# A rebuilt front, scales from exponent bits, and later keys in an attention and expert kernel on one core

## The chip, the cores and the metric

The kernel runs on one core of one Trainium2 chip. The time is the device time of one launch in microseconds; lower is better. The kernel before took 339.72 us, the median of three runs (338.96 to 340.51).

## The reference

The input x holds 8 batches of 256 rows of 128 values; ctx holds 8 batches of 64 rows of 64 values.

```
x = x + attention(layernorm(x), ctx)     # 16 heads of 8, q/k/v/out projections with biases
x = x + ffn(layernorm(x))                # both layernorms: (x - mean) / sqrt(var + 1e-5)
ffn(h) = sum over 8 experts e of  (silu(h @ Wg[e]) * (h @ Wu[e])) @ Wd[e]
# Wg, Wu: 8 x 128 x 512;  Wd: 8 x 512 x 128;  float32 throughout
```

Every row goes through all eight experts, so the expert products are the bulk of the work.

## The kernel before, in words

Precision comes from pairs of float16 parts: an operand is scaled by a power of two, cast to a high part, and the rest is cast as a low part. A product is then three matmuls: high by high, low weight by high, high weight by low. The scales of the expert weights are found at run time from the weights' square sums, by cutting the exponent out of a float32 (shift right, shift left), multiplying and taking a reciprocal.

The rows are worked in four chunks of two batches (512 rows). **The expert loop** has 32 units a chunk, 8 experts by 4 blocks of 128 hidden columns, and 4 more half-width units at the very end. In unit i TensorE (PE) does gate and up (six matmuls of 512 columns, function `gate_up`) and the down product of unit i-3 (three more, `down`). ScalarE (ACT) takes the silu or tanh of the gate (`gate`) and casts the hidden tile's high part (`high`), VectorE (DVE) multiplies (`hidden`), GpSimd (POOL) makes the low part (`low`, L427). In chunk 0 ACT and DVE also cast the weights: `weight_high` (L550) and `weight_low` (L785), one pair of a 128x512 tile in three of four units, for the next expert.

**Attention** of a chunk is cut into 22 steps (0 to 21) for each batch and laid into the units of the chunk before: `pieces` and `OFF` give at which unit step 0 of each batch stands; `scores` and the row maxima are steps 0 to 3, the exponentials steps 9 to 12, the value product 15, the projection 17, the second layernorm's roots (POOL, `root2`) 18, its rows (ACT, `rows2`) 19, and the transposed, cast rows 21. Batches 2 and 3 lie in chunk 0, at units 3 and 8 of it. Query and key operands of batches 2 and up are copied to their places by DMAs of SyncE's queue (`query_operands`, `key_operands`). The keys of batches 4 to 7 are made in two halves: `keys(1)` and `keys(2)` on PE at units 5 and 7 and `key_parts(1)`, `key_parts(2)` (L718, L720) on DVE at units 6 and 8.

**The front** is all that comes ahead of unit 0: loads, and the attention of batches 0 and 1 in float32, interleaved by hand. It has: transposes of ctx and of the normed rows; `scores(b, r)` for four groups r of heads; DVE's row maxima (L742); their transpose (`maxima_T`) and ACT's copy of it into the operands (`shift_rows`, L518); `shifted(b, r)`, the same scores transposed with the maximum subtracted; ACT's exponentials (L532); `values` (a half with the values and a half with ones, which gives the sums of the softmax); DVE's reciprocal of the sums (L758) and the product (L760); `project`; the residual (L766); the second layernorm's statistics (L773, L776), POOL's roots (L365), the normed rows (ACT L541, DVE L878), their transposes (`rows2_T`, L1064), and the high and low casts (L547, L780). "Bound steps" are the square sums of ctx and the attention weights (ACT, L464), which three small float32 matmuls add over the partitions (L1118 to L1120) and DVE turns into scales. The expert weights' square sums come from gram matmuls (`weight_gram`, L1071, eight of 128 columns for each pair of experts and matrix) for gate and up and from ACT (L491) for down.

All orders are written out by hand: each engine's queue is in program order, and semaphores hold the dependences. POOL makes the operands of batches 2 and 3 (`key_operand`, L352) before its first `low`. The waits are of this form (`scores` in the loop, `gate_up`):

```
if b == CB: pe.wait_ge(s_fac, 1)
pe.wait_ge(s_qop, 192 * (b // CB))          # the copied query operands
...
if i >= 2: pe.wait_ge(s_h, i - 1)           # the up half of unit i: hidden tile of unit i-2
```

## Time and profile before

| what | us |
|---|---|
| median of the runs | 339.72 |
| the profiled execution | 339.85 |
| its span | 338.0 |
| PE busy | 321.6 (95%) |
| ACT busy | 238.6 (71%) |
| DVE busy | 225.8 (67%) |
| POOL busy | 194.3 (57%) |

The span goes from the first to the last instruction of the profiled execution; 1.85 us of its time lie around it. A matmul of 512 columns is shown with about 0.38 us though the next one starts 0.22 us after it: its end is modelled, so it is the starts that show PE's pace.

### The profile page before, as it was taken

Reading aid. Unit: us, or ns where it says so; the run is one execution under the profiler, and the core shown is the slowest. Engines: PE = TensorE matmul, PEld = TensorE weight load, DVE = VectorE, ACT = ScalarE, POOL = GpSimd, SP = SyncE. Lnnn points to the kernel's source line nnn. Section 1 sums busy time; section 2 is a strip of 40 time slices with the busy share of each in tenths; the row PEclk is TensorE's granted clock in tenths of the full one; section 3 lists DMA queues with packets and bytes.
Section 4 is the critical chain, followed back from the end, with each engine's and each line's share of the span. In section 5 each row is a group of like instructions: output and inputs, shape, how many; then the busy total and the mean of one; then the engine's idle time right before and its main releaser. Section 6 shows DMA issues by size and latency. Waiting matters only on the chain.

```text
span 338.0 us, 5459 instructions
## 1 busy us (share of the span) xinstructions
PE 321.6 (95%) x1838; PEld 167.0 (49%) x1838; DVE 225.8 (67%) x402; ACT 238.6 (71%) x439; POOL 194.3 (57%) x219
## 2 busy tenths in 40 slices
PE   7899779998999999999999999999999999999995
PEld 7677434444454345554544444454545444444464
DVE  6977898978877656666859678877664443343334
ACT  4878586699867766697855766787865765665664
POOL 6251387564754774776456764554565765556563
PEclk9979999999999999999999999999999999999999
DMA  3993100000001000000001000000000000000000
GB/s 107 351 354 110 40 8 2 0 0 2 2 11 30 19 2 8 23 3 0 2 13 44 4 3 31 0 3 0 2 1 3 0 0 31 2 0 0 4 0 31
DMA packets 14880, 10.51 MB, mean 31 GB/s; under 512 B 3842, under 2 KB 12804, under 8 KB 14852
## 3 DMA queue, kind: packets, MB, share of 16 engines
q1 hardware_dynamic: 14194, 10.13, 10.0%
q8 instruction: 14, 0.23, 0.3%
q10 hardware_dynamic: 658, 0.04, 0.1%
q14 instruction: 14, 0.11, 0.1%
HBM read 7.74 MB, written 1.05 MB: 26 GB/s over the span
## 4 chain that ended last, share of the span: by engine, by line
PE 70%; DVE 11%; ACT 8%; issue 6%; POOL 4%; POOLq 0%; DVEq 0%; ACTq 0%
PE ps L1175 19%; PE ps L1172 19%; PE ps L1169 19%; PE ps L1051 3%; PE ps L1042 2%; POOL hl L427 2%; ACT hh L613 2%; PE ps L1028 2%; DVE nmax L742 2%; DVE h L903 2%; DVE w L785 2%; PE ps L982 1%; DVE r_sum L758 1%; ACT w L550 1%; POOL rstd L365 1%
## 5 line engine op out<-in xcount | busy, mean ns | idle before, releaser
L427 POOL TENSOR_TENSOR hl<-h,hh 128x512 f16<-128x512 f32 (+1 forms) x131 | 149.3, 1143 | 112.3 <-ACT hh L613 112.1
L903 DVE SCALAR_TENSOR_TENSOR h<-ps,fac,sg 128x512 f32<-128x512 f32 (+1 forms) x81 | 58.4, 722 | 62.4 <-ACT sg L604 61.6
L1172 PE MATMUL ps<-xh,w 128*128 128x512 f16 (+1 forms) x264 | 98.4, 373 | 1.3 <-DVE w L785 1.2
L1169 PE MATMUL ps<-xh,w 128*128 128x512 f16 (+1 forms) x264 | 98.4, 373 | 0.9 <-ACT xh L547 0.5
L1175 PE MATMUL ps<-xl,w 128*128 128x512 f16 (+1 forms) x264 | 98.4, 373 | 0.0
L604 ACT ACTIVATE sg<-ps,fac 128x512 f32<-128x512 f32 (+1 forms) x81 | 53.8, 664 | 44.6 <-PE ps L1175 44.5
L613 ACT CAST hh<-h 128x512 f16<-128x512 f32 (+1 forms) x132 | 79.0, 598 | 4.3 <-DVE h L903 2.8
L1175 PE MATMUL ps<-hl,w 128*128 128x512 f16 (+1 forms) x132 | 49.2, 373 | 1.7 <-POOL hl L427 1.7
L906 DVE SCALAR_TENSOR_TENSOR gated<-sg,ps 128x512 f32<-128x512 f32 x51 | 34.9, 684 | 22.1 <-ACT sg L606 21.6
L1172 PE MATMUL ps<-hh,w 128*128 128x512 f16 (+1 forms) x132 | 49.1, 372 | 0.3 <-DVE w L785 0.3
L1169 PE MATMUL ps<-hh,w 128*128 128x512 f16 (+1 forms) x132 | 49.2, 373 | 0.1
L606 ACT ACTIVATE sg<-ps,fac 128x512 f32<-128x512 f32 x51 | 35.1, 688 | 13.3 <-PE ps L1175 12.0
L1172 PEld LDWEIGHTS ps<-xh,w 128*128 128x128 f16 x264 | 25.8, 98 | 32.4 <-DVE w L785 4.2
L1169 PEld LDWEIGHTS ps<-xh,w 128*128 128x128 f16 x264 | 25.8, 98 | 31.8 <-DVE h L903 1.8
L1175 PEld LDWEIGHTS ps<-xl,w 128*128 128x128 f16 x264 | 25.8, 98 | 28.9 <-DVE xl L780 0.3
L910 DVE SCALAR_TENSOR_TENSOR h<-ps,gated 128x512 f32<-128x512 f32 x51 | 35.3, 691 | 5.3
L785 DVE SCALAR_TENSOR_TENSOR w<-w,wscale 128x512 f16<-128x512 f32 x24 | 23.9, 997 | 8.9 <-ACT w L550 8.9
L534 ACT ACTIVATE prob<-ps,steps 128x512 f32<-128x512 f32 x24 | 16.5, 689 | 7.9 <-PE ps L1042 7.9
L1175 PEld LDWEIGHTS ps<-hl,w 128*128 128x128 f16 x132 | 12.8, 97 | 18.1 <-POOL hl L427 3.7
L742 DVE TENSOR_REDUCE nmax<-ps 128x8 f32<-128x512 f32 (+1 forms) x28 | 21.0, 757 | 0.3 <-PE ps L1028 0.2
L550 ACT ACTIVATE w<-w,wscale 128x512 f16<-128x512 f32 x24 | 17.2, 722 | 1.6 <-DVE wscale L854 1.6
L1172 PEld LDWEIGHTS ps<-hh,w 128*128 128x128 f16 x132 | 12.9, 98 | 9.4 <-issue 0.7
(164 smaller groups left out, 321.1 us busy)
## 6 DMA issues: line engine op xcount, KB each, us to landing
w<-in_L_ffn_Wg SPq DMA_DIRECT2D x4, 512.0 KB, 7.9
w<-in_L_ffn_Wu SPq DMA_DIRECT2D x4, 512.0 KB, 8.5
w<-in_L_ffn_Wd SPq DMA_DIRECT2D x4, 512.0 KB, 9.2
x_sb<-in_x SPq DMA_DIRECT2D x3, 256.0 KB, 9.2
q_op<-q_hi SPq DMA_DIRECT2D x24, 32.0 KB, 1.9
out_rows<-y_sb SPq DMA_DIRECT2D x3, 256.0 KB, 2.1
q_op<-q_lo SPq DMA_DIRECT2D x12, 32.0 KB, 1.9
k_op<-k_rows SPq DMA_DIRECT2D x24, 8.0 KB
```

The lines of the kernel that those rows point to most:

```text
L427: pool.tensor_tensor(hl[i % 4][:, cols], h32[:, i % 4, cols], hh[i % 4][:, cols], ALU.subtract).then_inc(s_hl, 1)
L604: nc.scalar.activation(sg[i % 2][:, cols], ps[:, u % 2, cols], ACT.Silu, scale=fac[:, 7:8]).then_inc(s_sg, 1)
L606: nc.scalar.activation(sg[i % 2][:, :], ps[:, u % 2, :], ACT.Tanh, scale=fac[:, 0:1]).then_inc(s_sg, 1)
L613: nc.scalar.copy(hh[i % 4][:, cols], h32[:, i % 4, cols]).then_inc(s_hh, 1)
L742: nc.vector.tensor_reduce(nmax[:, :, r0:r1, :].rearrange("p t r j -> p r t j"), ps[:, bank:bank + n, :].rearrange("p r (t j k) -> p r t j ...
L785: nc.vector.scalar_tensor_tensor(out=w16[:, 3 + m, e, :], in0=w32[:, m, e, :], scalar=wscale[:, m:m + 1], in1=w16[:, m, e, :], op0=ALU.mul ...
L903: nc.vector.scalar_tensor_tensor(out=h32[:, i % 4, cols], in0=ps[:, 2 + u % 2, cols], scalar=fac[:, 1:2], in1=sg[i % 2][:, cols], op0=ALU. ...
L906: nc.vector.scalar_tensor_tensor(out=gated[i % 2][:, :], in0=sg[i % 2][:, :], scalar=1.0, in1=ps[:, u % 2, :], op0=ALU.add, op1=ALU.mult). ...
L910: nc.vector.scalar_tensor_tensor(out=h32[:, i % 4, :], in0=ps[:, 2 + u % 2, :], scalar=H_SCALE, in1=gated[i % 2][:, :], op0=ALU.mult, op1= ...
L1169: nc.tensor.matmul(dst, w16[:, m, e, cols], hi, start=start, stop=False)
L1172: nc.tensor.matmul(dst, w16[:, 3 + m, e, cols], hi, start=False, stop=False)
L1175: return nc.tensor.matmul(dst, w16[:, m, e, cols], lo, start=False, stop=stop)
```

## The change

- **Loads.** The value weight moves to SyncE's queue; the down weights of experts 0 to 3 come first of theirs, those of experts 4 to 7 last of all weights.
- **POOL.** The clears come together at the start; the clear of the float16 key rows moves behind batch 1's key operands. POOL norms batch 1's rows (DVE before) and chunk 1's rows (ACT before), two of these ahead of the scales and two behind `root2(0)`. It adds the bound sums, and `add_bo(0)` also waits for batch 1's maxima. The key operands of batches 2 and 3 move from ahead of the loop into units 1, 2 and 5, 6.
- **ACT.** Squares for the bounds move behind the values' copy; the down square sums move by one place or more, the last ones behind the exponentials. In units: the cast of down tile 0 moves from unit 1 to unit 0, the copy of the values of batches 2 and 3 from unit 3 to 4. `first_weight_high` casts the first 128 columns of gate and up ahead of the other 384; chunk 1's query cast (`query_high(1)`) comes behind these.
- **DVE.** The sums' reciprocal of batches 0 and 1 has a matmul group of its own (`first_sums`), apart from the values' (`first_values`). The weights' scales come from one chain for all three matrices: an exponent cut and one integer operation (a constant minus the bits) in place of multiply, reciprocal, multiply. The diagonals of the grams take one operation each. `first_weight_low` as on ACT. The first key parts move behind unit 0's hidden tile.
- **PE.** One bound matmul in place of three, behind `shifted(0, 1)`; gram groups stand between the steps; the sum of down squares is four matmuls of one column; `keys(0)` and `queries(1)` stand last ahead of unit 0.
- **Loop.** Batches 2 and 3 start at units 4 and 9. `keys(1)` with `key_parts(1)` stand at unit 16, `keys(2)` with `key_parts(2)` at unit 22.

The diff, cut to its core:

```diff
-        SH0_BANK = ((6, 0, 6, 0), (1, 2, 1, 2))
-        KEY_BANK = SH_BANK
-        GRAM_BANK = 5
+        SH0_BANK = ((0, 7, 0, 7), (1, 2, 3, 1))
+        ONES0_BANK, SQ_BANK, GRAM_BANK = 0, 5, 6
+        KEY_BANK = (SC_BANK, SH_BANK, SC_BANK)
...
-        OFF = ((3, 8),) + ((1, 7),) * (NC - 1)
+        OFF = ((4, 9),) + ((1, 7),) * (NC - 1)
...
+            sp.dma_start(wv_sb[0:DC, :], Wv).then_inc(s_wv, 16)
+            weights(0, (2, 0, 1))
+            weights(2, (2, 0, 1))
             rows(1)
             sp.dma_start(wo_sb[:, :], Wo).then_inc(s_wo, 16)
             sp.dma_start(bo_sb[:, :], bo.partition_broadcast(P)).then_inc(s_bo, 16)
             for e in range(4, E, 2):
-                weights(e)
+                weights(e, (0, 1))
+            for e in range(4, E, 2):
+                weights(e, (2,))
...
-            pool.memset(k_rows16[96:P, :, :, :], A_TOP).then_inc(s_krow, 1)
+            pool.wait_ge(s_krow, 1)
+            pool.memset(v32[:, :, :, :], 0.0).then_inc(s_vz, 1)
+            pool.memset(nmax_parts[:, :, :, :], 0.0).then_inc(s_np, 1)
+            pool.memset(v_ones_all2[:, :], 0.0).then_inc(s_vone, 1)
+            for j in range(2):
+                for a in range(2):
+                    pool.wait_ge(s_vone, 2 * j + a + 1)
+                    pool.memset(v_ones_all2[LK * j:LK * j + LK, 32 * a + DH * j:32 * a + DH * j + DH], 1.0).then_inc(s_vone, 1)
...
+                    pool.wait_ge(s_xn0, T)
+                    pool.wait_ge(s_nml, CB)
+                pool.wait_ge(s_xn, 4 * c + T)
...
+            def first_norm_rows(b):
+                pool.wait_ge(s_rstd, b + 1)
+                for t in range(T * b, T * b + T):
+                    pool.tensor_scalar(xn[:, t, :], x_sb[:, t, :], mv[:, t, 0:1], rstd[:, t:t + 1], ALU.subtract, ALU.mult).then_inc(s_xn, 1)
...
+            first_norm_rows(1)
             pool.wait_ge(s_mask, 2)
             pool.wait_ge(s_kl0, 1)
             pool.wait_ge(s_kop[0], J)
             for h in range(2):
                 key_operand(1, h)
+            pool.wait_ge(s_kop[1], 2)
+            pool.memset(k_rows16[96:P, :, :, :], A_TOP).then_inc(s_krow, 1)
+            pool.wait_ge(s_krow, 2)
+            pool.wait_ge(s_sq, 4)
+            pool.tensor_tensor(sums[:, 3:4], sums[:, 3:4], sums[:, 4:5], ALU.add).then_inc(s_sums, 1)
+            pool.tensor_scalar(sums[:, 0:1], sums[:, 0:1], 1.0 / P, None, ALU.add).then_inc(s_sums, 1)
             add_bo(0)
+            root(4, 8, 3)
+            for t in range(2):
+                norm_rows(1, t)
             scales()
-            root(4, 8, 3)
-            second_shift()
             root2(0)
+            for t in range(2, 4):
+                norm_rows(1, t)
             root2(1)
-            pool.wait_ge(s_kl, 1)
...
+                    if c == 0 and k in (1, 2):
+                        pool.wait_ge(s_kl, 1)
+                        key_operand(2, k - 1)
+                    if c == 0 and k in (5, 6):
+                        key_operand(3, k - 5)
...
             act.wait_ge(s_table, 1)
             nc.scalar.activation(silu_c[:, :], half_c[:, :], ACT.Silu).then_inc(s_table, 1)
-            for t in range(4):
-                second_rows(t)
+            act.wait_ge(s_o_ps, 1)
+            down_squares(1, prob[:, 0:2, :])
+            down_squares(2, prob[:, 2:4, :])
             rows2(0)
-            act.wait_ge(s_o_ps, 1)
-            down_squares(2, prob[:, 0:2, :])
+            act.wait_ge(s_wsq, 2)
+            down_squares(3, prob[:, 0:2, :])
+            rows_high(0)
             rows_T(1)
-            down_squares(3, prob[:, 2:4, :])
+            rows_high(1)
+            act.wait_ge(s_ws, 1)
+            for m in range(2):
+                first_weight_high(m, slice(0, P), s_wh0)
+            for m in range(2):
+                first_weight_high(m, slice(P, F), s_wh)
             act.wait_ge(s_scaled, 3)
             query_high(1)
-            rows_high(0)
-            act.wait_ge(s_ws, 1)
-            weight_high(0, 0)
-            rows_high(1)
-            weight_high(1, 0)
...
+                    if i == 0:
+                        weight_high(2, 0)
...
+            norm_stats(4, 8, s_x[2])
+            first_sums_inverse(0)
+            first_norm_out(0)
+            bounds_squared()
             bounds()
-            norm_stats(4, 8, s_x[2])
-            norm_out(0)
...
+            def down_norm():
+                dve.wait_ge(s_wb_ps, 1)
+                nc.vector.tensor_scalar(wnorm[:, 2:3], ps[:, SQ_BANK, 0:1], 1e-24, 1e24, ALU.max, ALU.min).then_inc(s_wm1, 1)
+
+            def weight_scales():
+
+                dve.wait_ge(s_wb_ps, 2)
+                nc.vector.tensor_scalar(wnorm[:, 0:2], ps[:, GRAM_BANK, 0:2], 1e-24, 1e24, ALU.max, ALU.min).then_inc(s_wm1, 1)
+                dve.wait_ge(s_wm1, 3)
+                nc.vector.tensor_scalar(wexp[:, :].bitcast(I32), wnorm[:, :].bitcast(I32), 24, 23, ALU.logical_shift_right, ALU.logical_shift_left).then_inc(s_wm1, 1)
+                dve.wait_ge(s_wm1, 4)
+                nc.vector.tensor_scalar(wscale[:, :].bitcast(I32), wexp[:, :].bitcast(I32), -1.0, float(ROOT_BITS), ALU.mult, ALU.add).then_inc(s_ws, 1)
...
-            norm_out(1)
-            weight_norms()
+            first_sums_inverse(1)
+            first_norm_out(1)
             residual(1)
             norm2(1)
+            weight_norms()
             weight_norms_all()
+            down_norm()
+            second_rows2()
+            weight_scales()
+            rows_low(0)
+            first_weight_low(0, slice(0, P), s_wh0, s_wl0)
+            rows_low(1)
+            first_weight_low(1, slice(0, P), s_wh0, s_wl0)
             gate_up_factors()
-            rows_low(0)
-            second_rows2()
-            weight_low(0, 0)
-            rows_low(1)
-            weight_low(1, 0)
+            for m in range(2):
+                first_weight_low(m, slice(P, F), s_wh, s_wl)
             query_low(1)
-            key_parts(0)
...
+                    if i == 0:
+                        key_parts(0)
                     if i == 1:
-                        down_factors()
                         weight_low(2, 0)
-                    if i in (6, 8):
-                        key_parts(i // 2 - 2)
+                        factors()
+                    if c == 0 and k == OFF[0][0] + 12:
+                        key_parts(1)
+                    if c == 0 and k == OFF[0][1] + 13:
+                        key_parts(2)
...
-            pe.wait_ge(s_sq, 4)
-            pe.wait_ge(s_ones_all, 1)
-            nc.tensor.matmul(ps[:, SH0_BANK[0][0], 0:4], ones_all[:, :], sums[:, 0:4], start=True, stop=False)
-            nc.tensor.matmul(ps[:, SH0_BANK[0][0], 0:1], ones_all[0:1, :], ones_all[0:1, 0:1], start=False, stop=False)
-            nc.tensor.matmul(ps[:, SH0_BANK[0][0], 3:4], ones_all[:, :], sums[:, 4:5], start=False, stop=True).then_inc(s_sq_ps, 1)
             pe.wait_ge(s_kop[1], 2)
-            for r in range(R):
-                pe.wait_ge(s_ql, R + (r + 1, R)[r // 2])
+            for r in range(2):
+                pe.wait_ge(s_ql, R + r + 1)
+                scores(1, r, S0_BANK[1][r])
+            weight_gram(0, 0)
+            pe.wait_ge(s_ql, 2 * R)
+            for r in range(2, R):
                 scores(1, r, S0_BANK[1][r])
             for r in range(2):
                 pe.wait_ge(s_nmT, r + 1)
-                pe.wait_ge(s_bd, 1)
                 shifted(0, r, SH0_BANK[0][r])
+            pe.wait_ge(s_nm, 3)
+            pe.wait_ge(s_sums, 2)
+            pe.wait_ge(s_ones_all, 1)
+            nc.tensor.matmul(ps[:, SQ_BANK, 0:4], ones_all[:, :], sums[:, 0:4], start=True, stop=True).then_inc(s_sq_ps, 1)
+            pe.wait_ge(s_nmT, R)
             for r in range(2, R):
-                pe.wait_ge(s_nmT, r + 1)
                 pe.wait_ge(s_p, r - 1)
                 shifted(0, r, SH0_BANK[0][r])
-            pe.wait_ge(s_nm, 3)
-            for m in range(2):
-                weight_gram(0, m)
+            weight_gram(0, 1)
             maxima_T(1, MT0_BANK)
             pe.wait_ge(s_vsb, 2)
             pe.wait_ge(s_vone, 5)
-            values(0)
+            first_sums(0)
             for r in range(2):
                 pe.wait_ge(s_nmT, R + r + 1)
                 shifted(1, r, SH0_BANK[1][r])
+            pe.wait_ge(s_nmT, 2 * R)
+            shifted(1, 2, SH0_BANK[1][2])
+            first_values(0)
+            pe.wait_ge(s_p, R + 1)
+            shifted(1, 3, SH0_BANK[1][3])
             weight_gram(1, 0)
-            for r in range(2, R):
-                pe.wait_ge(s_p, R + r - 1)
-                shifted(1, r, SH0_BANK[1][r])
-            weight_gram(1, 1)
             pe.wait_ge(s_wo, 16)
             project(0)
-            values(1)
-            for n in range(2, E // 2):
-                for m in range(2):
-                    weight_gram(n, m)
+            first_sums(1)
+            first_values(1)
+            for n, m in ((1, 1), (2, 0), (2, 1)):
+                weight_gram(n, m)
+            project(1)
+            for m in range(2):
+                weight_gram(3, m)
+            rows2_T(0)
             rows_T(1)
+            weight_norms_T()
+            warm(2, 0)
+            pe.wait_ge(s_bd, 1)
+            down_squares_spread()
+            weight_norms_spread()
+            pe.wait_ge(s_wm1, 2)
             keys(0)
-            project(1)
-            weight_norms_T()
+            rows2_T(1)
             pe.wait_ge(s_scaled, 3)
+            pe.wait_ge(s_ws, 1)
             queries(1)
-            rows2_T(0)
-            weight_norms_spread()
-            warm(6, 0)
-            down_squares_spread()
-            rows2_T(1)
...
+                    if c == 0 and k == OFF[0][0] + 12:
+                        pe.wait_ge(s_p, n_exp(CB, 2))
                         keys(1)
-                    if i == 7:
-                        pe.wait_ge(s_kl, 2)
+                    if c == 0 and k == OFF[0][1] + 13:
+                        pe.wait_ge(s_p, n_exp(CB + 1, R - 1))
                         keys(2)
```

## Rows read from the trace of the kernel before

**Rows 1.** Busy time by stretch: window, then busy (instructions) by engine, PE clock, DMA share, GB/s.

```profile
37.21:120.00 82.79, 75.61 (x408) 35.30 (x409) 68.57 (x112) 64.70 (x116) 51.28 (x51) 1.00 0.05 11
...
300.00:338.00 38.00, 34.57 (x198) 19.08 (x196) 15.02 (x25) 22.29 (x45) 20.87 (x21) 1.00 0.02 8
17.50:21.00 3.50, 3.15 (x22) 2.79 (x21) 3.33 (x8) 2.56 (x5) 1.41 (x2) 0.52 1.07 363
70.00:80.00 10.00, 9.41 (x49) 4.51 (x47) 7.39 (x10) 9.95 (x17) 6.07 (x6) 1.00 0.00 0
96.00:103.00 7.00, 7.00 (x55) 3.08 (x54) 3.21 (x7) 4.85 (x11) 3.45 (x6) 1.00 0.10 13
```

**Rows 2.** Timeline of PE, front: start, us, engine, line, what [idle before it <-releaser].

```profile
15.74 0.38 PE L1119 MATMUL ps<-ones_all 1*128 1x1 f32 x2
...
21.30 0.38 PE L1036 MATMUL ps<-ident,nmax_parts 128*128 128x128 f32 x2
...
36.29 0.44 PE L1064 MATMUL ps<-ident,xn 128*128 128x128 f32 x2 [1.09 <-DVE xn L878]
37.21 0.39 PE L1169 MATMUL ps<-xh,w 128*128 128x512 f16 x1 [0.47 <-ACT xh L547]
```

**Rows 3.** Timeline of PE, loop.

```profile
49.76 0.39 PE L1028 MATMUL ps<-k_op,q_op 96*128 96x256 f16 x2 [0.66 <-DVE nmax L742]
...
50.63 0.38 PE L1169 MATMUL ps<-xh,w 128*128 128x512 f16 x1
...
58.13 1.10 PE L997 MATMUL ps<-ctxT,yT 65*96 65x256 f32 x4 [0.84 <-DVE k_rows L720]
...
66.52 0.39 PE L1028 MATMUL ps<-k_op,q_op 96*128 96x256 f16 x2 [0.79 <-DVE nmax L742]
...
122.05 0.38 PE L1169 MATMUL ps<-xh,w 128*128 128x512 f16 x1
```

**Rows 4.** Timeline of DVE, front.

```profile
17.12 2.35 DVE L742 TENSOR_REDUCE nmax<-ps 128x16 f32<-128x1024 f32 x2
19.51 0.54 DVE L752 CAST nmax_parts<-nmax 128x32 bf16<-128x32 f32 x1
...
28.59 1.76 DVE L758 RECIPROCAL r_sum<-ps 128x256 f32<-128x256 f32 x1 [0.25 <-PE ps L1051]
...
33.13 0.30 DVE L776 BATCH_NORM_AGGREGATE mv<-stats 128x2 f32<-128x6 f32 x2
...
35.11 0.17 DVE L854 TENSOR_SCALAR wscale<-fac 128x2 f32<-128x2 f32 x1
```

**Rows 5.** Timeline of ACT, front: the exponentials of batch 1.

```profile
24.02 2.27 ACT L532 ACTIVATE prob<-ps 128x512 f32<-128x512 f32 x4 [0.77 <-PE ps L1042]
```

**Rows 6.** Timeline of POOL, front: the attention scales.

```profile
20.86 0.23 POOL L373 TENSOR_SCALAR steps<-inv_bound 128x1 f32<-128x1 f32 x1 [0.85 <-DVE inv_bound L798]
...
22.61 0.34 POOL L379 TENSOR_SCALAR steps<-bound,steps 128x1 f32<-128x1 f32 x1
```

**Rows 7.** One line (L348), POOL's normed rows: ns min/median/max.

```profile
L348 POOL TENSOR_SCALAR xn<-x_sb,mv,rstd x8: 793/804/1252, 68.5 to 159.1; 128x128 f32<-128x128 f32 x8
```

**Rows 8.** Timeline of DVE, loop.

```profile
43.90 2.97 DVE L785 SCALAR_TENSOR_TENSOR w<-w,wscale 128x512 f16<-128x512 f32 x2 [0.36 <-ACT w L550]
...
63.58 0.71 DVE L718 TENSOR_SCALAR k_rows<-ps,steps 96x512 f16<-96x512 f32 x1
```

**Rows 9.** One line (L785), DVE's weight casts: ns min/median/max.

```profile
L785 DVE SCALAR_TENSOR_TENSOR w<-w,wscale x24: 719/981/1657, 36.2 to 117.0; 128x512 f16<-128x512 f32 x24
```

**Rows 10.** Timeline of SP's queue: the query copies.

```profile
34.62 5.19 SPq L295 DMA_DIRECT2D q_op<-q_hi  x8
39.86 2.52 SPq L298 DMA_DIRECT2D q_op<-q_lo  x4
```

**Rows 11.** The page's DMA issues: KB each, median us to landing.

```profile
q_op<-q_hi SPq DMA_DIRECT2D x24, 32.0 KB, 1.9
```

**Rows 12.** Timeline of ACT, loop: the rows of batch 3.

```profile
118.49 0.37 ACT L547 ACTIVATE xh<-ps 128x256 f16<-128x256 f32 x1
```

More of the change, by code:

```diff
@@ L253, in _, with weights @@
         def _(sp):
-            def weights(e):
-                for m in range(3):
+            def weights(e, order):
+                for m in order:
                     dst = w32[:, m, e:e + 2, :]
@@ L1178, in gate_up @@
                 cols, rows = slice(P * u, P * u + P), half(i)
+                first = UNIT if i == 0 else EXPERT if i == 1 or c == 0 and u == 0 else 0
                 if i >= 2:
@@ L1183, in gate_up @@
                         pe.wait_ge(s_m, n_tanh(i - 1))
-                high_products(ps[:, u % 2, rows], 0, e, cols, xh[:, c % 2, rows], True, c == 0 and u == 0)
+                high_products(ps[:, u % 2, rows], 0, e, cols, xh[:, c % 2, rows], True, first)
                 if i % UN == 0:
@@ L1199, in down @@
                 pe.wait_ge(s_hh, i + 1)
[L1200 removed]
+                high_products(ps[:, bank, rows], 2, e, cols, hh[i % 4][:, rows], i == first, EXPERT if c == 0 and u == 0 else 0)
                 if i == NS - 1:
```

192 lines of the change are left out of this document (85 added, 107 removed).

## The prediction

> **What bounds the kernel now.** I read busy time by stretch first. From 120 us on PE is never short of work but at the end, where the last tiles drain for 3.4 us [rows 1]; nothing there is touched. What can move is the front, which ends where unit 0 starts at 37.21 us [rows 2], and the stretch from there to 120 us, where PE is idle for 82.79 - 75.61 = 7.2 us. PE's timeline shows where: unit 5 starts only at 50.63, behind a wait of 0.66 for the row maximum, and at 58.13 and 66.52 stand waits of 0.84 and 0.79, behind DVE's key parts [rows 3]. Between 49.76 and 50.63 stand four matmul groups of 512 columns, 0.22 us each; so a unit of nine costs PE 1.95 us, and every us that PE doesn't wait or work in these 120 us is a us of the time. In the front the chain changes engine at nearly every step: maxima (DVE), exponentials (ACT), reciprocal (DVE), statistics, roots (POOL), normed rows, casts. There each queue counts.
>
> **Front, up to batch 1's exponentials.** Until DVE's first maxima nothing ahead of it changes: the norm of batch 1's rows leaves DVE, but the key rows still come from ACT at the same time. From there:
> - The bound squares leave DVE's place ahead of the maxima that start at 17.12 [rows 4]; they start 0.25 earlier. The cast behind them took 0.54 while POOL added bo; `add_bo` now waits, so I take 0.19, what the same row's form cost for batch 0: another 0.35. Batch 1's maxima are ready at about 19.65.
> - PE reached their transpose only at 21.30 [rows 2], behind 16 gram matmuls. It ran at half rate: the granted clock of 17.5 to 21 is 0.52, so 1.2 GHz [rows 1], after a wait for the maxima and six matmuls of 1 to 4 columns, of 0.31 us a pair at L1119 [rows 2]. With eight grams moved ahead and one bound matmul left, I take the clock as kept, and the transpose at 19.9.
> - ACT's down squares no longer stand ahead of batch 1's shift rows. These run 20.3 to 21.8 and the exponentials end at 21.8 + 2.27 = 24.05, against 24.02 + 2.27 = 26.3 [rows 5]: 2.2 us earlier.
>
> **Front, to unit 0.** Batch 1's reciprocal started at 28.59 [rows 4]. It now needs only the sums (25.3, behind the projection of batch 0 and 16 matmuls) and a free DVE (statistics of batch 0 end at 25.65): it starts 2.9 us earlier. Behind it come reciprocal, product, projection, residual, statistics; these ended at 33.43 [rows 4] and now end at 29.6, since the weight norms (0.9 us) move behind them. From here two arms meet:
> - Rows: POOL's roots. Its queue now holds, from 21.1: roots of chunk 1 (1.3), two normed rows, the scales (2.1 from start of the first to the end of the last of six [rows 6]), `root2(0)` (1.7), two normed rows. A normed row is 0.80 to 1.25 us [rows 7]; so `root2(1)` starts at 29.6 (no wait) to 31.2, and its root is out at 30.7 to 32.3.
> - Scales: two diagonals (0.7), PE's `rows_T(1)`, which stands in front of the norms' transpose and waits for the same POOL rows (29.4 to 31.2), transpose and two small DVE steps (0.7), four one-column products and the spread. Priced as [rows 2] five pairs are 1.55 us. That gives 32.75 to 33.85. Then two small steps, `second_rows2` (0.6) and three scale steps of 0.2; the scales stood at 35.28 [rows 4] and now stand at 33.95 to 35.0. The shorter chain itself (one multiply and the reciprocal less) saves 0.4 of this.
> PE's keys (0.9), transposes (0.45) and chunk 1's queries (1.1) fit behind it; unit 0 starts at 35.1 to 36.2 and, as its low weights are 128 columns wide, doesn't stall: it ends at 36.5 to 37.6, where it ended at 39.05. Gain here 2.5 to 1.5.
>
> **Units 0 to 4.** A whole-tile cast on DVE costs 0.72 alone and up to 1.66 [rows 9]; two of them behind one another beside POOL's key operands took 2.97 [rows 8]. DVE now has, after unit 0's hidden tile starts at 38.1 (lower end): four hidden tiles, key parts (1.5), factors 0.5, four casts at 0.75 to 1.25: unit 4's hidden tile starts at 45.8 to 47.8, against 50.28. So DVE is no worse. What ends last is another thing: `query_high(1)` stood at 33.84 to 34.53 and now comes behind four weight casts, at 36.7 to 37.7 (end). Behind it SP's queue issues twelve copies, 34.62 to 42.38 [rows 10], each landing in 1.9 [rows 11]: 9.8 us from the cast to the last landing. So the queries land at 46.5 to 47.5. The first scores of batch 2 wait for them at the end of unit 4, where PE would be at about 44. Unit 5 starts 0.87 behind: 47.4 to 48.4 against 50.63. **Gain 2.7** (3.2 to 2.2), the whole of the front's included; 0.2 goes back, as one scores group that stood ahead of unit 5 is now behind it.
>
> Here a rule of the Trainium skill speaks against the change. First the rows: casts go from 0.72 to 1.66 [rows 9], the slow ones beside POOL's work. The page "SBUF — State Buffer", section "SBUF: two separate sides", says that DVE and POOL share one port pair as an exclusive lock, taken also by a DVE operation with two SBUF inputs against a POOL one that reads SBUF; the loser stops for the whole of the other. By the rule each cast could be behind a whole POOL operation, not partly; the rival below prices it from rows.
>
> **Units 5 to 12.** The two key products of PE (0.94 each) and DVE's key parts (0.71 for a pass [rows 8], two passes each, 3.1 in all with what lies between) leave. PE: -1.9 of work, and of the waits of 0.84 and 0.79 [rows 3] I leave 0.4. **Gain 3.1**; ends 1.9 and 3.6.
>
> **Units 16 and 22.** The same work returns. PE: +1.9. At unit 16 ACT is full, 9.95 of 10 us, and DVE has 7.39 [rows 1]; 1.5 more at once can't all hide, I take 0.8. At unit 22 DVE had 3.8 of 7 us free between 96 and 103 [rows 1], so nothing. **Loss 2.7**; ends 1.9 (all of DVE hidden) and 4.9 (none).
>
> **Chunk boundary.** Batch 3's last rows were cast at 118.49 to 118.86 [rows 12], and unit 32 started at 122.05 [rows 3], 3.2 later. One unit is 1.95 to 2.2 later now. I take 0.2; ends 0 and 2.2. Key copies: SP's wait is now for `key_parts(2)`, some 8 us later than before; 24 issues of 0.65 to 0.73 and a landing end 5 us ahead of unit 33, so 0.
>
> **Sum.** -2.7 + 0.2 - 3.1 + 2.7 + 0.2 = -2.7. The profiled execution took 339.85 (span 338.0 and 1.85 around it); it becomes 337.15. Its offset from the median of 339.72 is 0.13, so **337.0**. The terms' ends, not all at once, give 335.6 to 338.3 for this case.
>
> **The rivals.**
> - Port contention in units 1 to 4: the four casts at 1.66 each [rows 9] and both key operands behind them: DVE's tile for unit 4 at 49.5 rather than 46.8, unit 5's maximum late by 1.3: 338.3. For it: the 2.97 row. Against: two POOL key operands stand here, four before. 0.08. It is also what the page's rule would give.
> - The clock falls late. From 29.5 to 33 PE now waits for POOL and DVE with small matmuls between, and only 2 warm transposes in place of 6. If 1.2 GHz is granted for 3.5 us as in [rows 1] and half of that is PE's bound, +1.7: 338.7. Against: PE waited 1.09 and 0.47 just ahead of unit 0 before [rows 2] without a fall. 0.14.
> - Work doesn't stay at PE: the early fall at 17.5 stays, the bound steps between 18 and 21 cost double, +1.0: 338.0. 0.05.
> - Slower: the later keys. From unit 13 ACT and DVE, not PE, set the pace; then all of 4.9 is lost there, only 1.9 is won in units 5 to 12, and the boundary costs a unit (2.2): -2.2 + 0.2 - 1.9 + 4.9 + 2.2 = +3.2, so 342.9. It decides once PE's idle time between units 13 and 32 grows by more than 3 us. For it: ACT's 9.95 of 10. Against: key parts are DVE's, and DVE has room there. 0.08.
> - Better: the query copies land before PE needs them or PE's waits in units 2 to 12 go altogether: 2.3 more, 334.7. 0.09.
>
> **How the numbers follow.** The forecast has 0.56. The range takes in the rivals up to the contention and clock ones with their spread, and most of the better one: 334.3 to 339.7. A measurement of this kernel tells 0.5% (1.7 us) from no change. Faster (below 338.0): 0.49 of the forecast, 0.09 better, 0.09 of the three in the middle: 0.67. Slower (above 341.4): 0.08. Same: 0.25.
>
> **What the profile would show.** Right: transposes of batch 1's maxima near 19.9 at a full clock, its exponentials' end near 24, reciprocal near 25.7, unit 0 near 35.6, a wait of PE for the query copies ahead of unit 5 near 48, no wait at units 6 to 8, DVE fuller at unit 16. Wrong: `rows_T(1)` waiting for POOL beyond 31.2, a granted clock below 1 between 30 and 40, PE waits of more than 1 us at unit 16, 22 or 32. The forecast fails if units 13 to 32 take over 4 us more than before.

## The result

The kernel after took 333.3 us, median of four executions (333.08 to 333.56), beside 339.42 for the kernel before on the same chip: ratio 0.9827, 95% interval 0.981 to 0.9843. Forecast were 337.0 and 334.3 to 339.7, so it came out 3.7 us below the forecast and 1.0 below the range. Measured a second time (the first experiment), the same kernel took 335.06, ratio 0.9872 [0.9852, 0.9893]: in four of five executions TensorE's clock fell for a few us. Both are faster than before by clearly more than the 0.5% that a measurement of this kernel tells from no change; the size differs by 1.8 us.

| what | before | after |
|---|---|---|
| the profiled execution, us | 339.85 | 333.08 |
| its span | 338.0 | 331.3 |
| PE busy | 321.6 (95%) | 318.5 (96%) |
| unit 0 starts | 37.21 | 34.02 |
| unit 5 starts | 50.63 | 45.93 |
| unit 13 starts | 71.72 | 63.25 |
| unit 32 starts | 122.05 | 115.32 |

Behind unit 32 both kernels take the same (215.95 and 215.98 us of span), so the whole gain, 6.73 us of span, lies ahead of it. By stretch, against the forecast:

| stretch | forecast | measured |
|---|---|---|
| to unit 5's start | +2.7, 0.2 back | +4.70 |
| units 5 to 12 | +3.1 | +3.77 |
| units 13 to 31 | -2.7, -0.2 | -1.74 |
| sum | +2.7 | +6.73 |

Some 0.4 to 0.8 us of the sum is not the change's: the profiled execution of before was that much longer than the kernel's medians (339.42 here, 339.08 later). The run `keys_late` below shows where it lies. Its program is that of before up to unit 5, but its clock is 1.00 from 17.5 to 21 us, where the profile of before has 0.52; it transposes batch 1's maxima at 20.53 (21.30 before), and starts unit 0 at 36.49 and unit 5 at 49.91, both 0.72 earlier. So 0.72 of the first row is the early fall of the clock, which the front of before can go without too. PE in `keys_late`, first the busy time by stretch (columns as in [rows 1], with the length first), then the transpose:

```profile
17.50:21.00 3.50, 2.92 (x31) 2.18 (x33) 3.33 (x7) 2.97 (x5) 1.28 (x1) 1.00 1.07 363
```

```profile
20.53 0.44 PE L1038 MATMUL ps<-ident,nmax_parts 128*128 128x128 f32 x2
```

### The profile page after: what moved, and what is told of

The parts are those of the page before. It is cut to its first block, busy times and chain, and to the rows that moved or that the text cites. A ratio compares the mean times of both kernels' runs of the same rounds, so it can differ in the third digit from the quotient of the medians.

```text
span 331.3 us, 5459 instructions
## 1 busy us (share of the span) xinstructions
PE 318.5 (96%) x1836; PEld 165.4 (50%) x1836; DVE 223.3 (67%) x398; ACT 237.8 (72%) x437; POOL 199.9 (60%) x225
## 4 chain that ended last, share of the span: by engine, by line
PE 71%; DVE 10%; ACT 7%; issue 5%; POOL 3%; SPq 3%; DMA 1%; POOLq 0%; DVEq 0%; ACTq 0%
PE ps L1220 20%; PE ps L1217 19%; PE ps L1214 19%; PE ps L1089 3%; DVE w L803 2%; PE ps L1050 2%; PE ps L1064 2%; POOL hl L431 2%; SPq L297 1%; ACT hh L618 1%; DVE gated L924 1%; DVE h L928 1%; DVE nmax L745 1%; PE ps L1096 1%; ACT q_op L517 1%
## 5 line engine op out<-in xcount | busy, mean ns | idle before, releaser
L803 DVE SCALAR_TENSOR_TENSOR w<-w,wscale 128x512 f16<-128x512 f32 x22 | 23.1, 1049 | 5.0 <-ACT w L547 4.8
L1217 PEld LDWEIGHTS ps<-hh,w 128*128 128x128 f16 x132 | 12.9, 98 | 8.7 <-issue 0.7
L1214 PEld LDWEIGHTS ps<-hh,w 128*128 128x128 f16 x132 | 12.9, 97 | 8.7 <-issue 0.9
```

The source lines that it names most:

```text
L803: nc.vector.scalar_tensor_tensor(out=w16[:, 3 + m, e, :], in0=w32[:, m, e, :], scalar=wscale[:, m:m + 1], in1=w16[:, m, e, :], op0=ALU.mul ...
L1214: nc.tensor.matmul(dst, w16[:, m, e, cols], hi, start=start, stop=False)
L1217: nc.tensor.matmul(dst, w16[:, 3 + m, e, cols], hi, start=False, stop=False)
```

## The profile after

PE in the front of the kernel after: start, busy, engine, line, what, and the idle time ahead of it with its releaser. These answer to [rows 2].

```profile
14.79 0.41 PE L1058 MATMUL ps<-ident,nmax_parts 128*128 128x128 f32 x2 [0.71 <-DVE nmax_parts L757]
...
19.36 0.39 PE L1058 MATMUL ps<-ident,nmax_parts 128*128 128x128 f32 x2
...
29.81 0.66 PE L1036 MATMUL ps<-ident,xn 128*128 128x128 f32 x4
30.31 0.27 PE L1115 MATMUL ps<-ident,wnorm 128*2 128x128 f32 x1
...
30.63 0.95 PE L1124 MATMUL ps<-wsq,ones_all 128*128 128x1 f32 x8
31.51 0.38 PE L1119 MATMUL ps<-wnormd,ones_all 2*128 2x2 f32 x2
31.84 1.11 PE L1019 MATMUL ps<-ctxT,yT 65*96 65x128 f32 x8
32.79 0.38 PE L1102 MATMUL ps<-ident,xn 128*128 128x128 f32 x2
33.01 1.02 PE L1045 MATMUL ps<-xnT,wq_s 128*128 128x512 f32 x2
34.02 0.38 PE L1214 MATMUL ps<-xh,w 128*128 128x512 f16 x1
```

Batch 1's maxima are transposed at 19.36 (19.9 was forecast, 21.30 stood before), and from 29.8 on no bracket stands behind any line: PE goes from the rows' transposes to unit 0 without a wait, where it waited 1.09 and 0.47 before.

DVE in the front of the kernel after, which answers to [rows 4]:

```profile
25.61 1.74 DVE L762 RECIPROCAL r_sum<-ps 128x256 f32<-128x256 f32 x1
...
29.54 0.30 DVE L789 BATCH_NORM_AGGREGATE mv<-stats 128x2 f32<-128x6 f32 x2
29.76 0.26 DVE L853 SCALAR_TENSOR_TENSOR gated<-ps,ident 128x128 f32<-128x128 f32 x1
...
30.62 0.28 DVE L858 TENSOR_REDUCE wnormd<-ps 2x1 f32<-2x128 f32 x1 [0.38 <-PE ps L1115]
...
31.70 0.60 DVE L892 TENSOR_SCALAR xn<-x_sb,mv,rstd 128x128 f32<-128x128 f32 x2
...
32.61 0.17 DVE L873 TENSOR_SCALAR wscale<-wexp 128x3 int32<-128x3 int32 x1
...
39.63 1.30 DVE L803 SCALAR_TENSOR_TENSOR w<-w,wscale 128x512 f16<-128x512 f32 x1
...
41.28 1.22 DVE L803 SCALAR_TENSOR_TENSOR w<-w,wscale 128x512 f16<-128x512 f32 x1
```

The reciprocal at 25.61 hits the forecast 25.65; the statistics end at 29.84 (29.6). The scales stand at 32.78, where 33.95 to 35.0 was forecast: from here on the front is earlier than my sum.

The last exponential of batch 1 on ACT (after, answers to [rows 5]) and a pair of POOL's normed rows (after, answers to [rows 7]):

```profile
23.45 0.60 ACT L529 ACTIVATE prob<-ps 128x512 f32<-128x512 f32 x1 [0.33 <-PE ps L1064]
...
28.16 1.59 POOL L359 TENSOR_SCALAR xn<-x_sb,mv,rstd 128x128 f32<-128x128 f32 x2
```

The exponentials end at 24.05, as forecast; a normed row takes 0.80, the low end of 0.80 to 1.25.

SP's queue in the kernel after, the query copies (answers to [rows 10]), and PE at the end of unit 4:

```profile
35.84 5.25 SPq L297 DMA_DIRECT2D q_op<-q_hi  x8
41.13 2.51 SPq L300 DMA_DIRECT2D q_op<-q_lo  x4
```

```profile
42.56 0.39 PE L1217 MATMUL ps<-xh,w 128*128 128x512 f16 x1 [0.65 <-DVE w L803]
...
44.00 0.39 PE L1217 MATMUL ps<-xh,w 128*128 128x512 f16 x1 [0.40 <-DVE w L803]
...
45.07 0.38 PE L1050 MATMUL ps<-k_op,q_op 96*128 96x256 f16 x2 [0.46 <-DMA q_op<-q_lo]
...
45.93 0.38 PE L1214 MATMUL ps<-xh,w 128*128 128x512 f16 x1
```

PE waits for the copies as forecast, at the place forecast, but at 45.07 and for only 0.46: from the query cast's end (35.75) to there are 9.3 us, against 9.8 in my sum, and the cast came 1.0 us ahead of its earliest forecast (36.7). Two waits for DVE's weight casts stand ahead of it that I hadn't.

The same casts were the place of a rival. Beside POOL's key operands and low parts they took 1.30, 1.22, 0.86 and 1.06, in all 4.44, where four at 1.66 was the rival's price. POOL's operation beside each began first and ended at 40.38, 41.95, 43.40 and 45.04; the casts ended at 40.93, 42.50, 43.95 and 45.59, each 0.55 later. So a cast finishes a fixed time behind the end of POOL's operation, and pays only the rest of it that is left when it starts. The Trainium skill, "SBUF — State Buffer", section "SBUF: two separate sides", has the operation that starts first hold the shared ports for the whole instruction while the other fully blocks; the four casts agree. By this a cast of 1.66 would need 1.11 of POOL's operation still to run (an estimate from these rows: 1.66 - 0.55), and here 0.31 to 0.75 was left.

Busy time by stretch of the kernel after: window, length, then busy (instructions) of PE, weight load, DVE, ACT and POOL, granted clock, DMA share, GB/s. First the stretch of [rows 1] that was at half clock, then the end of the front, units 5 to 12, units 13 to 31, and the two places at which DVE now makes the key parts.

```profile
17.50:21.00 3.50, 3.09 (x33) 2.01 (x32) 2.67 (x12) 3.22 (x8) 1.50 (x2) 1.00 1.05 387
29.50:33.00 3.50, 3.47 (x30) 3.14 (x29) 2.54 (x16) 1.47 (x4) 1.65 (x5) 1.00 0.01 2
...
45.93:63.25 17.32, 17.32 (x90) 8.61 (x89) 15.91 (x29) 13.78 (x25) 13.74 (x14) 1.00 0.00 1
63.25:115.32 52.07, 48.67 (x280) 23.14 (x279) 42.16 (x64) 43.19 (x76) 33.60 (x34) 1.00 0.05 10
75.67:77.19 1.52, 1.52 (x9) 0.70 (x8) 1.48 (x3) 1.44 (x4) 1.13 (x1) 1.00 0.00 0
92.81:94.33 1.52, 1.52 (x8) 0.50 (x6) 1.48 (x3) 1.42 (x3) 1.22 (x2) 1.00 0.00 0
```

The early fall to half clock is gone (1.00 in place of 0.52), and none came elsewhere. In units 5 to 12 PE isn't idle at all (17.32 of 17.32, which is 80 groups of 512 columns at 0.2165). The key products start at 72.57 and 89.48 and take PE 0.86 each from start to start. While DVE makes the key parts it is full (1.48 of 1.52), and so is ACT at the first (1.44), yet PE loses nothing (1.52). Behind the first it doesn't wait before 88.03; behind the second it waits 0.77 at 95.17 for a weight cast, which it does without the later keys too (0.69 at 98.60 in the run with the keys early, below).

## The experiments

In three groups, each timed beside the kernel before, whose median was 339.0 to 339.1 in all three. The clock fell in some executions and not in others. Its mean over an execution tells which: I take 0.997 and above as without a fall ("clean" below), 0.993 to 0.995 as with one, 0.983 to 0.99 as with a longer one or more. Only one execution of each run was profiled, so where the others fell isn't known. Since a fall costs about 1 to 2 us and comes or not in the same kernel, changes are compared between clean executions (kernel after: 333.3).

**The same kernel again**

No edit.

> The changed kernel once more, as the yardstick of this group. Every theory: 333.3 us, within 0.5, with unit 0 near 34.0 us and unit 5 near 45.9.

335.06 (333.3 to 335.29), ratio 0.9872. One of five was clean and took 333.3, the median of the first measurement. Busy time by stretch in the profiled execution of this run, columns as above:

```profile
43.00:45.00 2.00, 1.50 (x5) 0.22 (x4) 2.00 (x4) 1.46 (x3) 1.51 (x2) 1.00 0.19 50
45.00:46.00 1.00, 0.58 (x3) 0.36 (x4) 1.00 (x2) 1.00 (x3) 0.46 (x2) 0.82 0.00 0
46.00:49.00 3.00, 3.00 (x8) 1.06 (x7) 1.20 (x2) 0.81 (x3) 1.09 (x1) 0.50 0.00 0
```

After 45 us PE is granted 0.50, 1.2 GHz, for a little over 3 us, behind a stretch in which it had waited for the weight casts and the copies. Unit 6 starts 2.0 late (50.13 against 48.10), of which 0.34 stood already at unit 0 (34.36): 1.7 for the fall, the price of the rival "the clock falls late". It came in part of the executions and behind another stretch than the one I named (29.5 to 33), more than ten us later.

**Keys back at units 5 to 8, all else of the change kept**

```diff
-        KEY_BANK = (SC_BANK, SH_BANK, SC_BANK)
+        KEY_BANK = (SC_BANK, SH_BANK, SH_BANK)
...
-                    if c == 0 and k == OFF[0][0] + 12:
-                        key_parts(1)
-                    if c == 0 and k == OFF[0][1] + 13:
-                        key_parts(2)
+                    if i in (6, 8):
+                        key_parts(i // 2 - 2)
...
-                    if c == 0 and k == OFF[0][0] + 12:
+                    if i == 5:
...
-                    if c == 0 and k == OFF[0][1] + 13:
+                    if i == 7:
```

> The changed kernel with keys(1), keys(2) and their key parts put back to units 5 to 8; batches 2 and 3 still start at units 4 and 9, the front stays. Theory A (the later keys are worth 2.0 us net: units 5 to 12 won 3.8, units 13 to 32 lost 1.7): 335.3 us, unit 5 at 45.9, unit 13 about 3.8 later than in the changed kernel. Theory B (they are worth nothing net, as forecast, and the loop's extra gain comes from the start one unit later): 333.3, unit 13 about 3 later, unit 32 even. Theory C (they cost more later than they free early): below 333.

337.2, ratio 0.9945 [0.9919, 0.9972]; clean 336.88, with a fall 338.35. So the later keys are worth 3.6 clean (3.3 between executions with a fall), where my terms gave 3.1 - 2.7 = 0.4. Its stretches, unit 5 to 13 and 13 to 32, and the waits of PE in the first of them:

```profile
46.19:67.78 21.59, 19.62 (x97) 9.71 (x96) 19.78 (x34) 14.34 (x27) 14.53 (x14) 1.00 0.00 1
67.78:119.07 51.29, 47.35 (x273) 21.70 (x272) 38.78 (x59) 42.34 (x75) 32.52 (x33) 1.00 0.05 11
```

```profile
53.68 1.10 PE L1017 MATMUL ps<-ctxT,yT 65*96 65x256 f32 x4 [0.84 <-DVE k_rows L723]
...
64.74 0.39 PE L1048 MATMUL ps<-k_op,q_op 96*128 96x256 f16 x2 [1.04 <-DVE nmax L745]
```

The same two stretches of the kernel before:

```profile
50.63:71.72 21.09, 19.45 (x97) 9.77 (x96) 18.68 (x33) 14.62 (x26) 14.34 (x14) 1.00 0.00 1
71.72:122.05 50.33, 47.29 (x271) 21.46 (x270) 38.36 (x59) 41.81 (x74) 30.34 (x32) 1.00 0.05 11
```

Against after: 4.27 us are won in units 5 to 12 and 0.78 lost from 13 to 31. The 4.27 are 2.30 of PE's work and all of its 1.97 of idle time. Both waits in it are for DVE, which was busy 19.78 of 21.59. With 3.87 of DVE's work gone they don't shrink, they go, though DVE is as full as ever (15.91 of 17.32, 92% both times): PE is now the engine that ends last, at its full pace. From 13 on PE's work grows by 1.32, and its idle time falls from 3.94 to 3.40: the key products went in part into time in which PE waited anyway.

**The kernel before with the later keys alone**

The same edit the other way round, with the waits for the copies that it needs.

> The kernel before with only this part: keys(1) with key_parts(1) at unit 15, keys(2) with key_parts(2) at unit 21 (step 12 and 13 of batches 2 and 3, which still start at units 3 and 8), the front untouched. Theory A: 2.0 us faster than before, 337.4. Theory B: no change, 339.4. Theory C: slower, 341 or more.

337.65 (337.27 to 337.96), ratio 0.9958 [0.9946, 0.9971]: 1.4 us against the median beside it. Its stretches:

```profile
49.91:67.33 17.42, 17.42 (x90) 8.55 (x89) 15.86 (x29) 14.43 (x27) 13.46 (x13) 1.00 0.00 1
67.33:119.87 52.54, 48.34 (x279) 23.00 (x278) 42.25 (x63) 42.75 (x75) 30.52 (x33) 1.00 0.05 10
```

Units 5 to 12 take 17.42 here and 21.09 before, the same gain; from 13 on 2.21 is lost (50.33 before), close to my 2.7. So the same edit gains 1.4 on the old kernel and 3.6 on the new: with the new front and start the keys left where they were cost more in 5 to 12 (21.59) and less is lost behind. Of the 2.21, 1.16 is idle time of PE, and one wait for a weight cast, 1.68 at 89.99, is most of it (0.33 before). Why that wait is long in this kernel alone was not taken apart.

**Only the first half of the keys early**

```diff
-                    if c == 0 and k == OFF[0][0] + 12:
+                    if i == 6:
                         key_parts(1)
...
-                    if c == 0 and k == OFF[0][0] + 12:
-                        pe.wait_ge(s_p, n_exp(CB, 2))
+                    if i == 5:
+                        pe.wait_ge(s_vsb, 6)
                         keys(1)
```

> The changed kernel with only keys(1) and key_parts(1) back at units 5 and 6; keys(2) stays at unit 22. Both early cost 3.6 us in clean executions (336.85 against 333.25). Theory A (each half costs what DVE can't hide in units 5 to 8): half, 335.1. Theory B (one half fits, only the second overloads DVE): 333.8.

The median is 334.84, clean too: 1.5 above after; the second half is the other 2.0 (336.88). Both halves cost, neither stands for all.

**Batches 2 and 3 start at units 3 and 8 again**

```diff
-        OFF = ((4, 9),) + ((1, 7),) * (NC - 1)
+        OFF = ((3, 8),) + ((1, 7),) * (NC - 1)
```

> The changed kernel with batches 2 and 3 started at units 3 and 8 as before, one unit earlier (the later keys then stand at units 15 and 21). Theory A (the query copies would not have landed): PE waits about 2.5 to 3 us at unit 3 and the time is 1.5 to 2.5 longer, though units 13 to 32 get 0.5 to 1 back. Theory B (the one unit later costs at the later end and wins nothing early): 1 us faster.

337.69, ratio 0.995 [0.993, 0.997], 4.4 above the clean executions of after, more than expected. PE's waits in the front part of its loop, with total, count and longest, and its clock there:

```profile
PE ps L1050 <- DMA q_op<-q_lo: 4.0, 1, 4.0
```

```profile
40.00:44.00 4.00, 1.13 (x7) 0.70 (x5) 3.96 (x8) 3.23 (x7) 3.44 (x4) 0.97 0.21 55
44.00:46.00 2.00, 0.84 (x4) 0.47 (x5) 0.83 (x3) 0.51 (x1) 1.12 (x1) 0.50 0.07 17
46.00:49.00 3.00, 3.00 (x9) 1.08 (x8) 1.20 (x2) 0.66 (x2) 0.00 (x0) 0.50 0.00 0
```

The copies land at 45 either way; a unit earlier in the program PE stands before them for 4.0 us and then has half the clock for some 5 us. No execution of this kernel was clean: five have a mean clock of 0.995 and took 337.01 to 337.24, seven 0.987 to 0.99 and took 337.62 to 338.66. So the 4.4 are two things. Between executions with one fall (335.06 for after) the start is worth 2.1, as expected; the rest is the clock, which falls each time behind a wait of 4.0 us and in part of the executions behind the shorter waits of after. The start one unit later is what makes the rebuilt front pay: this kernel and `keys_late` differ by the front and the moves in the first units that go with it, and they took 337.69 and 337.65 (337.11 and 337.65 between executions of clock 0.995). The later start puts one more unit of work ahead of the copies' user. From unit 13 on it matters by 0.37 (51.70 here, 52.07 after).

**The grams of the first pair behind the maxima again**

```diff
                 scores(1, r, S0_BANK[1][r])
-            weight_gram(0, 0)
...
+            weight_gram(0, 0)
             weight_gram(0, 1)
             maxima_T(1, MT0_BANK)
```

> The changed kernel with its first gram group (8 matmuls) moved back from between batch 1's scores to beside the second one. Theory D (the gram group between the steps is what keeps the clock up): the granted clock falls to 1.2 GHz somewhere between 15 and 21 us, batch 1's exponentials end about 1.0 later, and the time is 0.5 to 1.0 longer, 334.0. Theory E (the six small bound matmuls were what let the clock fall, and they are gone): the clock stays and the time is 333.3 within 0.4.

334.73, ratio 0.9858 [0.9839, 0.9877]; clean 333.66, with a fall 334.77. In its profile the fall is back in the front:

```profile
16.00:18.00 2.00, 1.67 (x11) 1.31 (x10) 1.97 (x3) 1.65 (x5) 0.00 (x0) 1.00 1.09 365
18.00:20.00 2.00, 1.88 (x13) 1.67 (x13) 1.93 (x9) 1.67 (x3) 0.61 (x1) 0.62 1.05 387
20.00:22.00 2.00, 2.00 (x20) 1.44 (x22) 0.21 (x4) 0.45 (x2) 1.83 (x3) 0.52 1.05 378
```

The place itself costs some 0.35 (333.62 and 333.70 were clean); the fall here 1.1.

**The same, with three small products more where the bound products were**

The one bound matmul of the kernel after stays in its place.

```diff
             maxima_T(0, MT0_BANK)
+            pe.wait_ge(s_ones_all, 1)
+            for _ in range(3):
+                nc.tensor.matmul(ps[:, GRAM_BANK, 0:1], ones_all[:, :], ones_all[:, 0:1], start=True, stop=True)
```

> The changed kernel with its first gram group moved back as before and, in addition, three small float32 products of one column (six matmuls, about 0.9 us, their result unused) between the transpose of batch 0's maxima and batch 1's scores, where the kernel before had its bound products. Theory D (light work of PE from 14 to 17 us lets the clock fall at 17 to 18): 1.2 GHz from about 17.5 on in nearly every execution, unit 0 at 35.5 or later, 334.8. Theory E (where or whether the clock falls isn't set by this stretch): executions with and without a fall as for the changed kernel, clean ones at 334.0.

334.32, ratio 0.9861 [0.9837, 0.9885]; three of six clean at 333.64 to 333.73, two at 334.9, one at 336.21. With PE's light stretch much as it was before, half of the executions don't fall, and in the profile of `keys_late`, whose front is that of before, the clock is 1.00 from 17.5 to 21. So my reason for "I take the clock as kept" (eight grams ahead, one bound matmul left) doesn't decide it.

**Sums and values in one matmul group again**

```diff
-            first_sums(0)
+            values(0)
...
-            first_values(0)
...
-            first_sums(1)
-            first_values(1)
+            values(1)
...
-            first_sums_inverse(0)
-            first_norm_out(0)
+            norm_out(0)
```

> The changed kernel with the sums of batches 0 and 1 in one matmul group with the values again, in the place of the sums. Theory A (DVE's reciprocals sit on the front's chain and each now waits for 16 more matmuls, 0.9 us): batch 1's reciprocal 0.9 later, since DVE gets free of batch 0's statistics about 0.9 later; unit 0 near 34.9, time +0.9: 334.2 without a clock fall. Theory B (hidden behind POOL's rows and the weights' sums): unit 0 and time unchanged, 333.3.

334.56, ratio 0.9869 [0.9848, 0.9889]; clean 334.28 to 334.57: 1.1 us, the largest single step of the front that was tried. In the profiled execution (336.11) the clock fell at a third place:

```profile
8.00:10.00 2.00, 1.45 (x6) 0.89 (x6) 1.84 (x5) 0.86 (x4) 1.58 (x2) 0.76 1.06 326
10.00:12.00 2.00, 2.00 (x6) 1.29 (x5) 1.00 (x3) 1.22 (x3) 1.84 (x2) 0.50 1.08 339
12.00:14.00 2.00, 2.00 (x16) 1.94 (x15) 1.31 (x3) 1.57 (x5) 1.57 (x2) 0.89 1.09 363
```

Up to there PE's program is the same as in the kernel after, which had 1.00 there.

**Two more steps in the scales**

```diff
-                nc.vector.tensor_scalar(wscale[:, :].bitcast(I32), wexp[:, :].bitcast(I32), -1.0, float(ROOT_BITS), ALU.mult, ALU.add).then_inc(s_ws, 1)
+                nc.vector.tensor_scalar(wup[:, 0:3], wexp[:, :], 2.0 ** 65, None, ALU.mult).then_inc(s_wst, 1)
+                dve.wait_ge(s_wst, 1)
+                nc.vector.reciprocal(winv[:, 0:3], wup[:, 0:3]).then_inc(s_wst, 1)
+                dve.wait_ge(s_wst, 2)
+                nc.vector.tensor_scalar(wscale[:, :], winv[:, 0:3], W_TOP, None, ALU.mult).then_inc(s_ws, 1)
```

> The changed kernel with its weight scales again by multiply, reciprocal and multiply instead of one integer operation on the exponent bits: two dependent steps of 0.2 us more on DVE. Theory A (this chain ends last ahead of unit 0): scales and unit 0 0.4 us later, time +0.4: 333.7 in executions whose clock never falls. Theory B (PE's own queue of keys, transposes and queries ends last there): unit 0 within 0.1, time unchanged at 333.3.

333.3 (333.09 to 333.42), all clean: nothing. The scales do stand 0.4 later (33.46 against 32.78, in an execution that ran 0.26 behind already), unit 0 starts 0.2 later and unit 1 no later. In the kernel after DVE has the scales, does one more step and then waits 0.80 for ACT's first weight cast, which stands behind the cast of batch 1's rows and so behind PE's transposes at 32.79. The scales by exponent bits, for which I had put 0.4, bring nothing.

**The first unit's weights cast whole**

```diff
-            for m in range(2):
-                first_weight_high(m, slice(0, P), s_wh0)
-            for m in range(2):
-                first_weight_high(m, slice(P, F), s_wh)
+            for m in range(2):
+                weight_high(m, 0)
```

and the same for the low parts on DVE and the waits in `gate_up`.

> The changed kernel with gate and up of expert 0 cast whole (512 columns) ahead of unit 0, not the first 128 columns first. Theory A (at unit 4 PE waits for the query copies, whose start doesn't depend on the order of these casts): unit 0 ends 0.5 to 0.9 later, unit 5 starts within 0.2 of before the edit, time +0.1. Theory B (the first columns are worth what unit 0 gains): unit 5 and the time 0.5 to 0.9 later, 334.0.

333.38 (333.28 to 335.23), ratio 0.9829. Unit 1 starts 1.1 late (36.66), unit 5 at 46.01 as in after. PE doesn't wait for the copies here, and 0.33 in place of 0.65 for the first cast: what the first columns win in after is waited away again in these two waits.

**The query cast ahead of the 384 columns**

```diff
             for m in range(2):
                 first_weight_high(m, slice(0, P), s_wh0)
+            act.wait_ge(s_scaled, 3)
+            query_high(1)
             for m in range(2):
                 first_weight_high(m, slice(P, F), s_wh)
-            act.wait_ge(s_scaled, 3)
-            query_high(1)
```

> The changed kernel with chunk 1's query cast ahead of the casts of the other 384 columns on ACT. Theory A (the copies behind it end PE's wait at unit 4): copies start 1.1 us earlier, the wait of 0.46 us for them goes, unit 5 up to 0.4 earlier, time -0.3: 333.0. Theory B (DVE's casts set units 1 to 4): the 384-column casts 0.6 later, unit 1 and all behind it up to 0.6 later, 333.9.

333.25 (332.95 to 335.08), clean 333.14. Unit 5 starts at 45.5 and the wait for the copies is gone, but the gain, 0.1 to 0.2, can't be told from none.

**That and the factors moved to unit 3, to take the casts' waits away**

```diff
                         weight_low(2, 0)
+                    if i == 3:
                         factors()
```

> Chunk 1's query cast ahead of the 384-column casts, and the three last factor steps on DVE moved from unit 1 to unit 3, so that expert 1's first low weights are cast 0.45 earlier. Theory A (PE's waits of 0.65 and 0.46 us at units 3 and 4 are for these two things): both shrink, 0.5 to 0.8 us faster, 332.6 in clean executions. Theory B (another wait takes their place): 333.2.

333.27 (333.22 to 333.43), ratio 0.9826 [0.981, 0.9841]. The wait for the copies is gone, the waits of 0.65 and 0.40 for the casts stay (both in unit 4). No version tried beats the kernel after by what can be measured.

## Why the prediction was wrong

The direction and most of the mechanisms held; three terms were mis-sized, all to the same side. Of the 3.7 us that are missing, 3.2 are the first of them by the run with the keys early: without the later keys I would have forecast 337.0 + 0.4 = 337.4, and that kernel took 336.88 clean.

- **"Units 16 and 22 ... Loss 2.7" with "Units 5 to 12 ... Gain 3.1": the largest step that failed.** The net of 0.4 is 3.6 by the run with the keys early. In units 5 to 12 I left 0.4 of PE's two waits [rows 3] standing without a reason; both were behind DVE's work, they went whole, and the stretch shrank by 3.77 for my 3.1 (by 4.27 against the run with the keys early, where PE's idle time had grown to 1.97). In 13 to 31 I charged PE's 1.9 in full and 0.8 for DVE at unit 16. The two products take 0.86 each, PE has no wait at DVE's key parts of unit 16, and against before PE's work grew by 1.38 and its idle time by 0.36, in all 1.74 for the 2.9 that I had with the boundary; against the run with the keys early it is 0.78.
- **"Gain here 2.5 to 1.5" for the front, and with it "Gain 2.7" at unit 5.** Measured were 3.19 at unit 0's start, 3.52 at its end (39.05 and 35.53), to which my 2.5 to 1.5 refers, and 4.70 at unit 5. From the end of the statistics to the scales I summed 4.35 to 5.4; the trace has 2.94 (29.84 to 32.78). I had laid behind one another what ran side by side: the four one-column products (30.63 to 31.51, 0.22 each and not 0.31) ran while DVE did its two small steps at 30.62 to 31.15, and the diagonals took 0.47, not 0.7. POOL's rows came near their low end, so `rows_T(1)` stood at 29.81 (29.4 to 31.2 in my sum). Because unit 0 then started 1.1 to 2.2 early against the forecast, the query cast and all twelve copies moved with it; the copies' own time was 9.3 for 9.8. And 0.72 of the 4.70 is the early fall of the clock in the profile of before: I counted its going as the change's gain, and the kernel before goes without it too. In the kernel with the keys early this surplus was lost again further on (below), so it alone would have saved little.
- **"As its low weights are 128 columns wide, doesn't stall"** was nearly true (unit 0 took 1.51 for my 1.4) and worth nothing, since the waits of unit 4 take it back; the 0.4 of the scales were worth nothing either.
- **The start one unit later** I priced by what it gives back, 0.2 and 0.2. Left undone it costs 4.4, of which 2.1 without the clock. The forecast knew that the copies end last there, but gave the start that hides them no price.
- **The clock.** "I take the clock as kept" came true in all four executions of the first measurement and in one of five of the second. That it did so in the first four was luck: nothing in the edit secures it. The rival had 0.14. With the fall the kernel takes 335.06, within the range; without it 333.3, below it.
- **The rivals.** "Better", 334.7, is nearest: PE's waits did go altogether in units 5 to 12. Contention showed in two waits of 0.65 and 0.40 but didn't move DVE's tile of unit 4 (45.52; 45.8 to 47.8 was forecast). "Slower" needed over 3 us more idle PE between units 13 and 32: it had 0.36 more than before (3.40 against 3.04).

How the two larger terms hang together: in the kernel with the keys early the front's gain, 4.44 at unit 5, was 3.94 at unit 13 and 2.98 at unit 32; with the keys later, 6.73 of it and theirs stayed.

## What to carry to other kernels

When work of two engines is moved out of a stretch, its price is the bound engine's share and, besides, every wait of that engine behind the other's share, whole: here 2.30 and 1.97 us, where PE was the kernel's bound and DVE 92% busy. What the work costs where it goes isn't a property of the edit: it was 0.8 us in the new kernel and 2.2 in the old one, so it wants a run in the kernel it is meant for. And if a chain of copies has a fixed length, all that is won ahead of its start counts only when their user is placed late enough: here a start one unit later was worth more (2.1 with the clock alike) than every single step of the front that was tried (1.1 at most).

## What the hardware showed that I had not expected

- The same program falls to 1.2 GHz at one place, at another, or not at all: the kernel after without a fall in four of four executions, then with one in four of five (at 45 to 49 in the profiled one); the kernel with joined values at 9 to 12.5; the one with the grams back at 18.5 to 22; the kernel before at 17.5 to 21, and the same front in `keys_late` at 36.7 to 40. What it costs hangs on the place: 1.7 us at 45 to 49, 1.1 in the middle of the new front, 0.7 in that of the old. In units 0 and 1 of `keys_late` it costs nothing by unit 5, which stands 0.72 ahead of the profile of before as unit 0 did: PE would have waited there. So executions of the kernel before with a mean clock of 0.997 and above (338.76 to 339.66) and of 0.994 and 0.995 (338.75 to 339.83) can't be told apart. What picks the place stays open: neither the light stretch nor the place of the grams decides alone.
- In the first microseconds the records show a granted clock of 1.00, yet float32 transposes run at half pace, till about 6.3 us in the kernel after, 6.9 in the one before, 4.8 in the repeated run. First the kernel after, then the repeated run, PE:

```profile
4.99 1.58 PE L1004 MATMUL ps<-ident 128*128 128x128 f32 x7
...
7.75 0.41 PE L1030 MATMUL ps<-ident,xn 128*128 128x128 f32 x2 [0.31 <-DVE xn L703]
```

```profile
4.84 0.93 PE L1004 MATMUL ps<-ident 128*128 128x128 f32 x7
...
8.09 0.41 PE L1030 MATMUL ps<-ident,xn 128*128 128x128 f32 x2 [1.24 <-DVE xn L703]
```

Seven transposes take 1.58 in one and 0.93 in the other. It costs nothing: the execution with the fast transposes is the later one at the next wait, by 0.34, and still at unit 0 (34.36 against 34.02). Those 0.34 come from a load: DVE's first copy of the key weights waited 2.34 for its DMA there and 2.00 in the other. Together with the place of the clock's fall (0.72) this is what a forecast taken from a single profile carries.
